# Next head's QKV weight load issued one NF4 chunk earlier, and the last NF4 chunk's lines moved behind the first weight split

### What is the reference?

```python
def dequant_nf4(q, absmax, shape):
    return (NF4_CODE[q.reshape(-1)].reshape(-1, 64) * absmax[:, None]).reshape(shape)

x = x + attn(layernorm(x), wq, wk, wv, wo)      # x: 2 x 1024 x 512
g = jnp.einsum('bsh,mh->bsm', y, Wg)            # y = layernorm(x); Wg, Wu, Wd: dequantised, M = 1792
u = jnp.einsum('bsh,mh->bsm', y, Wu)
x = x + jnp.einsum('bsm,hm->bsh', jax.nn.silu(g) * u, Wd)
```

### What does the change do?

On SyncE the QKV load for the next iteration is issued behind the load of chunk 4 rather than of chunk 5, so ahead of the store of chunk 3 and the load of chunk 5 in the same queue. On GpSimd the lines of chunk 5 are worked out behind `split_qkv(i, it + 1, 0, 2)`, the split of the value and key weights, rather than ahead of it. VectorE's order is as it was.

```diff
                     nf_load(i, it, m)
-                    if m == NF_CHUNKS - 1 and next_g is not None:
+                    if m == NF_CHUNKS - 2 and next_g is not None:
                         load_qkv(i, it + 1, next_g)
                     nf_store(i, it, m - 1)
...
                 split_wo(i, it)
-                for m in range(NF_PER_STEP + 1, NF_CHUNKS) if nf else ():
+                for m in range(NF_PER_STEP + 1, NF_CHUNKS - 1) if nf else ():
                     nf_lines(i, it, m)
                 if not last:
                     split_qkv(i, it + 1, 0, 2)
+                if nf:
+                    nf_lines(i, it, NF_CHUNKS - 1)
                 for j in range(BANKS):
                     normalise(i, c + 1, j)
```

### What did one profiled run look like?

The page is one execution under the profiler, slowest core; times in us unless marked ns, Lnnn a source line. Parts: engine busy times, 40 slices in busy tenths (PEclk is TensorE's granted clock), DMA queues, the critical chain, the costliest instruction groups (busy, mean ns, idle before and its releaser), DMA issues.

```text
span 1782.7 us, 26807 instructions
## 1 busy us (share of the span) xinstructions
PE 1689.3 (95%) x8452; PEld 1421.4 (80%) x8452; DVE 1065.1 (60%) x1959; ACT 545.3 (31%) x1624; POOL 979.2 (55%) x1442
## 2 busy tenths in 40 slices
PE   8798999899899979898999989899999999999999
PEld 7677878787787868687877878788888888888887
DVE  6767777677777676776667766744564233233233
ACT  3333433333343434333334433334431100100100
POOL 6667576666667673767566676623333343343341
PEclk8899999999999999999999999999999999999999
DMA  5212221322212221213222222211110010010002
GB/s 186 81 63 73 71 82 52 104 80 75 72 63 74 68 96 31 91 53 104 75 81 72 64 69 71 84 52 41 47 36 1 36 36 0 35 35 0 35 0 94
DMA packets 57999, 110.72 MB, mean 62 GB/s; under 512 B 7392, under 2 KB 41696, under 8 KB 53856
## 3 DMA queue, kind: packets, MB, share of 16 engines
q1 hardware_dynamic: 48736, 94.40, 15.7%
q10 hardware_dynamic: 9216, 15.73, 3.5%
HBM read 79.17 MB, written 15.20 MB: 53 GB/s over the span
## 4 chain that ended last, share of the span: by engine, by line
PE 62%; DVE 12%; POOL 10%; DMA 7%; issue 6%; SPq 2%; ACT 1%; POOLq 0%; DVEq 0%; ACTq 0%
PE ps_r L934 27%; PE ps_o L934 11%; PE ps_p L934 9%; PE ps_s L934 9%; DMA w_raw<-w_qkv_dram 5%; PE ps_s L1033 4%; POOL qkv_lo L321 3%; PE ps_p L1051 2%; POOL probs L370 2%; DMA nf_am<-absmax_dram 2%; POOL qkv_hi L317 2%; POOL nf_line L355 2%; DVE nf_line L672 2%; DVE nf_line L680 1%; DVE nf_line L671 1%
## 5 line engine op out<-in xcount | busy, mean ns | idle before, releaser
L934 PE MATMUL ps_r<-xnT_hi,qkv_hi 128*128 128x512 f32 x768 | 305.5, 398 | 2.7 <-DVE xnT_lo L644 1.4
L934 PE MATMUL ps_r<-xnT_lo,qkv_hi 128*128 128x512 f32 x768 | 301.5, 393 | 0.0
L934 PE MATMUL ps_r<-xnT_hi,qkv_lo 128*128 128x512 f32 x768 | 300.8, 392 | 0.0
L370 POOL TENSOR_TENSOR probs<-probs,rsum 128x512 f32<-128x512 f32 x128 | 135.2, 1058 | 254.9 <-DVE rsum L727 254.8
L523 ACT ACTIVATE probs<-masked_s,negmax 128x128 f32<-128x128 f32 x512 | 198.9, 391 | 201.0 <-DVE negmax L719 200.9
L934 PE MATMUL ps_r<-wo_hi,oT_hi 128*128 128x512 f32 x512 | 215.1, 420 | 0.2 <-DVE resid L792 0.2
L426 POOL TENSOR_SCALAR hT_hi<-h_full 128x512 fp32r<-128x512 f32 x56 | 95.2, 1699 | 215.2 <-DVE h_full L876 215.2
L1033 PE MATMUL ps_s<-kT,qT 128*128 128x128 f32 x1024 | 150.3, 304 | 59.8 <-DVE masked_s L711 55.0
L934 PE MATMUL ps_r<-wo_lo,oT_hi 128*128 128x512 f32 x512 | 204.6, 400 | 0.0
L934 PE MATMUL ps_r<-wo_hi,oT_lo 128*128 128x512 f32 x512 | 203.7, 398 | 0.0
L1033 PEld LDWEIGHTS ps_s<-kT,qT 128*128 128x128 f32 x1024 | 142.8, 213 | 72.7 <-DVE masked_s L711 63.7
(11 more groups left out here) (96 smaller groups left out, 3722.0 us busy)
## 6 DMA issues: line engine op xcount, KB each, us to landing
w_raw<-w_qkv_dram SPq DMA_DIRECT2D x15, 1536.0 KB, 8.9
w_raw<-w_o_dram SPq DMA_DIRECT2D x16, 1024.0 KB, 4.9
vshift<-vtile ACTq DMA_DIRECT2D x48, 256.0 KB, 3.8
nf_q<-codes_dram SPq DMA_DIRECT2D x84, 128.0 KB, 2.3
nf_am<-absmax_dram SPq DMA_DIRECT2D x168, 64.0 KB, 2.8
w_ffn_dram<-nf_line SPq DMA_DIRECT2D x84, 128.0 KB, 1.7
w_raw<-w_ffn_dram SPq DMA_DIRECT2D x7, 1536.0 KB, 6.2
out_dram<-resid SPq DMA_DIRECT2D x16, 256.0 KB, 2.0
```

What stands on the lines that cost most here:

```text
L370: pool.tensor_tensor(p, p, rsum[:, j, :, None].broadcast_to([P, 4, P]), ALU.mult).then_inc(sem("normalised"), 1)
L934: last = pe.matmul(ps, s, m, start=(a == 0), stop=(a == n - 1))
```

### What were the times without the change?

| what | before |
|---|---|
| device time, median of 3 (lowest, highest) | 1779.22 us (1779.1, 1780.46) |
| span of the profiled execution | 1782.7 us |
| busy: TensorE matmul | 1689.3 us (95%) |
| busy: VectorE | 1065.1 us (60%) |
| busy: GpSimd | 979.2 us (55%) |
| busy: ScalarE | 545.3 us (31%) |
| chain of waits by engine | PE 62%, DVE 12%, POOL 10%, DMA 7%, issue 6% |

### What happened to the run time?

The kernel now needs 2.0% more time.

The changed kernel takes 1814.33 us (median of 4 runs, 1811.46 to 1816.66) against 1779.16 us beside it (1778.96 to 1780.46): a ratio of 1.0198, 95% interval 1.0183 to 1.0212, or 35 us slower. The profiled execution took 1815.24 us.

A forecast was written before the change was run, and what follows sets the result against it. VectorE's order was taken to bound the attention iteration's second step, its first masking waiting for chunk 5's lines. Twelve iterations, each 3.7 us later, add 44 us to 1779.16: 1823 us predicted, 8 times in 10 between 1806 and 1840.

The forecast's parts named there:

- the lines must wait for the first weight split: Attention iteration's second step, GpSimd: chunk 5's lines (4.96 us) follow the value and key split, which ends near 481.8.
- the earlier load's place in the queue: SyncE's queue: nothing is queued ahead of the earlier QKV load, so it might land much sooner than 8.25 us.
- the likeliest case: Second step's first masking on VectorE: starts 3.7 us later, within 3.2 to 4.8, since some QKV loads take longer.
- The lines were to end 4.8 us later: GpSimd, second step: chunk 5's lines, now behind the split, end near 486.7, 4.8 us later than before.
- VectorE was to regain 1.6 us: VectorE before the first masking: chunk 5's four minima and maxima need about 1.6 us behind the split, instead of 3.24.
- its old 8.25 us: QKV load on SyncE: issued at 469.12 instead of 473.71, taking 8.25 us, so the split begins near 477.6.
- The split of the value and key weights was not waited for: GpSimd, second step: exponentials, sums, normalising and transposes wait for the masking, not this split; having it earlier buys nothing.
- The two iterations that open a sequence: First iteration of each sequence: takes chunk 5 behind its maskings, so it should hardly move.
- The feed-forward part: Feed-forward part of the kernel: untouched by the change.
- The other side: Whole kernel: faster by over 0.2%, chance 0.06.
- The strongest rival: Second step: split fills GpSimd's 2.65 us wait, load lands sooner, VectorE's gain outweighs: 0.5 us per iteration, 1773 us; faster 0.06.

### Why was the prediction right, and in what it was not?

**What made it slower.** The change makes the last NF4 chunk's lines late on GpSimd, and VectorE, whose order did not change, keeps the first masking of the step behind that chunk's minima and maxima. In twelve iterations the masking starts 2.98 us later on average, 35.8 us in all; 35.2 us were measured (1814.33 against 1779.16). That the two are so close is in part chance: in the two profiled executions the same iterations are 32.1 us longer together, and the spans differ by 30.7. When the minima and maxima in front of a step's first masking (chunk 5's, and in the first step chunk 2's) were moved behind the maskings, the changed kernel took 1772.74 us and the kernel before 1767.16. In the changed kernel the lines then ended as late as ever, yet of the 35 us about 6 were left. So VectorE's order, which makes the background chunk a gate in front of the masking, is the main cause, and not the lateness by itself.

**Why the lines are late: half missed.** The prediction said that the lines must wait for the first weight split (of the value and key weights), and spoke of the earlier load's place in the queue only as a possible help. The runs show two reasons, each enough by itself. With the load alone moved, the kernel took 1832.69 us: the chunk's codes and scales stand behind 1.5 MB in the queue, and in the iteration read GpSimd starts on them 11.3 us after the output weights' split instead of 7.8. (Whether their place in that queue or the transfers in flight beside them held them was not separated.) With GpSimd's order alone changed it took 1900.5 us: the split waits 9.45 us for a load that is still issued late. Together they cost 35 us and not 54 + 121, since the split fills the wait for the chunk's data, and the early load cuts the split's own wait from 9.45 us to 2.53 in the iteration read: in the changed kernel the lines start at 11.8 to 12.2 in eleven of the twelve iterations, little later than with the load alone (11.3 to 12.1). That the data did not come later still was luck: in the iteration read they landed 0.4 to 0.9 us before the split was done, and the prediction had put no delay on them. So, given the early load and VectorE's old order, GpSimd's new order is the better one: it takes 18 us back.

**The sum: right mechanism, terms mis-sized.** Predicted were 1823 us (1806 to 1840), from a masking 3.2 to 4.8 us later, 3.7 in the likeliest case; measured were 1814.33 us and 2.1 to 4.3, 2.98 on average. The lines were to end 4.8 us later and ended 4.04 later on average; VectorE was to regain 1.6 us and regained 1.05. These two misses nearly cancel, which is luck; what is left of the difference is mostly the 0.5 us that the likeliest case added for longer loads.

- The load was given its old 8.25 us, or more in other iterations ("some QKV loads take longer"). It took less: 7.0 in the iteration read, a median of 7.6 instead of 8.9 on the pages. Issued right behind the output weights' split, it let the first QKV split start mostly at 8.0 us after it rather than at 8.5. The lines (4.9 us) and the split (4.0) were as read, within 0.2 us. The iteration read was also one where the lines had ended early before, at 12.7 against 13.2 on average.
- The four minima and maxima came back to 1.35 us, as predicted (1.6). But 3.24 us before was one iteration's figure; in six of the twelve the split had not begun, or only just, and they took 1.3 to 1.8 already, so there was less to regain. The old masking started anywhere between 14.2 and 17.6; one iteration stood for all.

**The rest of the step was right.** The split of the value and key weights was not waited for: in the kernel before, the first `normalise` starts 0.8 to 2.8 us after it. The two iterations that open a sequence had little change (the first 1.4 us shorter, the second the same length). The feed-forward part, from the last split of output weights to the end, takes 513.7 us in both traces.

**The other side did not come.** The strongest rival had the load land sooner, the split fill GpSimd's wait for the chunk's data, and VectorE's shorter minima and maxima outweigh the shift, for a gain of 0.5 us per iteration. The first two came. But the lines still end 3.4 to 4.8 us later in these twelve iterations, and VectorE regains at most 1.9.

**Was it TensorE's clock?** TensorE idles longer in front of the score products, and the granted clock over the ten microseconds from there was 0.75 after and 0.83 before, so its lower level (1.2 GHz) held for half of the stretch after and for a third before; over the span it was 0.961 and 0.974. The rows before and after, of a view by stretches (length, busy us by engine with counts, then the granted clock, DMA share, GB/s):

```profile
485.87:495.87 10.00, 10.00 (x49) 8.92 (x50) 9.38 (x20) 7.53 (x34) 6.51 (x8) 0.83 0.00 0
...
497.50:507.50 10.00, 9.95 (x45) 8.86 (x46) 8.68 (x19) 7.21 (x33) 6.00 (x7) 0.75 0.00 0
```

It costs nothing that shows on top: TensorE's busy time is 1689.7 us after and 1689.3 before, and from the second to the fifteenth split of output weights the kernel before takes 1044.5 us and the changed one 1076.6, 32.1 more, which is less than the later maskings alone. So the wait for VectorE's masking, and not TensorE's speed, accounts for the loss.

### What carries over to other kernels?

A load moved ahead in a queue can delay what stands behind it: here the codes and scales behind the 1.5 MB landed some 3 us later (5.6 and 6.7 us from issue instead of 2.4 and 3.6). Before moving one, find what stands behind it and who waits for that first. Background work on an in-order engine is a gate wherever foreground work stands behind it in program order, so look for the consumer's position before moving the producer: here moving four instructions per step decided whether the same change cost 35 us or about 6. Two moves that each hurt can hurt less together when they fill the same wait, so a pair is judged by all four combinations.

### What did the runs show of the hardware that was not expected?

- Beside the early QKV load, transfers on ScalarE's queue landed later as well: a 256 KB one in 7.8 us and in 4.1 us before, the sixteen of 192 KB in a median of 6.9 us and of 3.3 before. The Trainium skill, "DMA: Bandwidth & Descriptors", section "Queues, rings and completion order", says that SyncE's and ScalarE's queues are rings on the same 16 DMA engines; the trace agrees, by these numbers. Whether chunk 5's data would have come sooner on another queue was not tried.
- VectorE's instructions with two tensor inputs stretched beside GpSimd's split: the third of the four minima and maxima took 0.42 us behind the split (changed kernel) and 1.48 us beside it (load moved alone), all four 1.35 and 3.25 us; GpSimd's rounding of the QKV weights (L317) took 0.62 us and up to 0.91. The Trainium skill, "SBUF — State Buffer", section "SBUF: two separate sides", describes a port pair that the two engines share under an exclusive lock, also for VectorE instructions with two SBUF inputs where the GpSimd instruction reads SBUF; these durations fit it.
